# A fused AdaLN, attention and mixture-of-experts kernel: the order of GpSimd's work and of the loads, the last sums, and the partitions per indirect transfer are changed

## The edit

- GpSimd's step: the product with the gate row (`gate_proj`) and the shared one (`gate_shared`) now run when the second block of scores is done, ahead of the second norm's power and of `norm2_rows`; the power of the first norm goes to the end of the step and is taken one batch further ahead.
- VectorE's step: `shared` and `router_choice` stand together ahead of `rms`; `out_norms` comes after `rms`; `norm1_stats` (for batch s+2) and `shared_out` stand behind `norm2_apply`, ahead of `slots`.
- SyncE's queue: the nine groups of weights are no longer issued in one run; two groups follow each batch's row.
- The last batch of the final sums goes by token tile of 128 rows, each with its own semaphore, half sum, matmuls, product, addition and store.
- Indirect transfers take the first 112 partitions (`USED`) of 128.

```diff
--- before.py
+++ after.py
@@ -29,6 +29,7 @@
 HROWS = B * N + 1
 YROWS = B * N * TOPK
 PAIRS = E // 2
+USED = SLOTS + CAP
 RING = 18
 YBUF = 4
 WBUF = 16
@@ -235,6 +236,7 @@
         e_gups = [ps_s[:, i, 0:2 * F] for i in range(NBUF)]
         e_hts = [ps_s[0:F, NBUF + i, 0:P] for i in range(NBUF)]
         ysum = [ps_a, ps_b]
+        ylast = [ps_b, ps_c]
         e_dn = [ps_c[:, 0:C], ps_o[:, 0:C]]
 
         def shared_bank(b):
@@ -333,8 +335,6 @@
                 sp.dma_start(egu[:, slot, 1], wu_v[r]).then_inc(S[f"ld_quad{slot}"], 16)
                 sp.dma_start(ed[:, slot], wd_v[r]).then_inc(S[f"ld_quad{slot}"], 16)
 
-            for r in range(QUADS):
-                load_quad(r, r)
             def store_h2(b):
                 sp.wait_ge(S["w_ready"], b + 1)
                 sp.dma_start(h2_v[b], h2row[b % HBUF][:]).then_inc(S[f"st_h{b % HBUF}"], 16)
@@ -342,6 +342,8 @@
             for b in range(2, B):
                 sp.wait_ge(S["h2_ready"], b - 1)
                 load_mod(b)
+                for r in range(2 * (b - 2), min(2 * (b - 1), QUADS)):
+                    load_quad(r, r)
                 store_h2(b - 2)
             store_h2(B - 2)
             store_h2(B - 1)
@@ -356,8 +358,8 @@
 
             def load_y(b):
                 for i in range(NT):
-                    sp.dma_start(y_in[b % YBUF][:, i].rearrange("p j c -> p (j c)"), y_v[NT * b + i]
-                                 ).then_inc(S[f"ld_quad{b % YBUF}"], 16)
+                    landed = S[f"ld_modb{i}"] if b == B - 1 else S[f"ld_quad{b % YBUF}"]
+                    sp.dma_start(y_in[b % YBUF][:, i].rearrange("p j c -> p (j c)"), y_v[NT * b + i]).then_inc(landed, 16)
 
             for b in range(YBUF):
                 load_y(b)
@@ -460,19 +462,21 @@
 
             def step(s):
 
-                if s < B - 1:
-                    power(rstd1[:], ve1[:], 0, "ln1_ve", "ln1_rstd", s + 2)
-                if s >= 1:
+                if s == 0:
+                    power(rstd1[:], ve1[:], 0, "ln1_ve", "ln1_rstd", 2)
+                else:
                     power(fac[:], fin[:], 0, "f5", "f_ready", s)
                 pool.wait_ge(S["q_taken"], s + 1)
                 seen(pool, S["pv"], 2 * s)
                 g.tensor_tensor(q_lam[:], qT[:, :, T:2 * T], lam_q[:], ALU.mult).then_inc(S["qlam_ready"], 1)
-                if s >= 1:
-                    power(rstd2[:], ve2[:], 0, "ln2_ve", "ln2_rstd", s)
-                    norm2_rows(s - 1)
+                pool.wait_ge(S["sc"], 2 * s + 2)
                 gate_proj(s)
                 if s >= 1:
                     gate_shared(s - 1)
+                    power(rstd2[:], ve2[:], 0, "ln2_ve", "ln2_rstd", s)
+                    norm2_rows(s - 1)
+                if s < B - 2:
+                    power(rstd1[:], ve1[:], 0, "ln1_ve", "ln1_rstd", s + 3)
 
             pool.wait_ge(S["c_lam"], 1)
             unramp_table()
@@ -495,15 +499,15 @@
             def get(q):
                 seen(pool, S["xtp"], q + 1 - XBUF)
                 seen(pool, S["wcol_ready"], q + 1 - XBUF)
-                g.indirect_dma_start(out=xr[q % XBUF], out_offset=None, in_=h2_dram,
-                                     in_offset=bass.IndirectOffsetOnAxis(ap=tok_ix[:, q:q + 1], axis=0),
+                g.indirect_dma_start(out=xr[q % XBUF][0:USED], out_offset=None, in_=h2_dram,
+                                     in_offset=bass.IndirectOffsetOnAxis(ap=tok_ix[0:USED, q:q + 1], axis=0),
                                      bounds_check=last_row, oob_is_err=False).then_inc(S[f"ld_xr{q % XBUF}"], 16)
 
             def put(q):
                 pool.wait_ge(S["ix_ready"], 2)
                 pool.wait_ge(S["e_evac"], q + 1)
-                g.indirect_dma_start(out=y_dram, out_offset=bass.IndirectOffsetOnAxis(ap=y_ix[:, q:q + 1], axis=0),
-                                     in_=e_out[q % OBUF], in_offset=None, bounds_check=last_y,
+                g.indirect_dma_start(out=y_dram, out_offset=bass.IndirectOffsetOnAxis(ap=y_ix[0:USED, q:q + 1], axis=0),
+                                     in_=e_out[q % OBUF][0:USED], in_offset=None, bounds_check=last_y,
                                      oob_is_err=False).then_inc(S[f"st_put{q % OBUF // 2}"], 16)
 
             for q in range(AHEAD):
@@ -669,10 +673,13 @@
 
             pair_steps(pair_step)
 
-            for b in range(B):
+            for b in range(B - 1):
                 act.wait_ge(S["y_out"], b + 1)
                 a.dma_start(out_t[b], pre[:, NT * b:NT * b + NT]).then_inc(S["st_out"], 16)
-            act.wait_ge(S["st_out"], 16 * B)
+            for i in range(NT):
+                act.wait_ge(S["y_out"], B + i)
+                a.dma_start(out_t[B - 1][:, i], pre[:, NT * (B - 1) + i]).then_inc(S["st_out"], 16)
+            act.wait_ge(S["st_out"], 16 * (B - 1 + NT))
 
 
 
@@ -1020,17 +1027,15 @@
             def step(s, par, h, hp):
                 if s >= 2:
                     router_scores(s - 2)
-                if s < B - 1:
-                    norm1_stats(s + 1)
-                if s >= 2:
                     shared(s - 2)
-                if s >= 1:
-                    out_norms(s - 1, 1 - par)
-                if s >= 2:
                     router_choice(s - 2)
+                if s == 0:
+                    norm1_stats(1)
                 rms(s, par)
                 if s == 0:
                     norm1_apply(1)
+                else:
+                    out_norms(s - 1, 1 - par)
                 mask(s, 0)
                 state_block(s)
                 if s >= 1:
@@ -1042,16 +1047,17 @@
                     norm2_columns()
                 if s >= 1:
                     residual(s - 1, 1 - par)
-                if 1 <= s < B - 1:
-                    norm1_apply(s + 1)
-                if s >= 1:
+                    if s < B - 1:
+                        norm1_apply(s + 1)
                     norm2_apply(s - 1, 1 - par)
+                if s < B - 2:
+                    norm1_stats(s + 2)
+                if 2 <= s < B - 1:
+                    shared_out(s - 2, par)
                 if s >= 3:
                     add_picks(s - 3)
                 if s >= 2:
                     slots(s - 2)
-                    if s < B - 1:
-                        shared_out(s - 2, par)
 
             def norm2_apply(b, par):
                 seen(dve, S["h2_mul"], b)
@@ -1122,15 +1128,30 @@
                 v.tensor_tensor(y[:, :, 0:3], y[:, :, 0:3], y[:, :, 3:6], ALU.add).then_inc(S["y_half"], 1)
 
             half_sums(0)
-            for b in range(B):
-                if b + 1 < B:
+            def last_half(i):
+
+                y = y_in[(B - 1) % YBUF]
+                dve.wait_ge(S[f"ld_modb{i}"], 16 * (B // 2) + 16)
+                v.tensor_tensor(y[:, i, 0:3], y[:, i, 0:3], y[:, i, 3:6], ALU.add).then_inc(S["y_half"], 1)
+
+            for b in range(B - 1):
+                if b + 2 < B:
                     half_sums(b + 1)
+                else:
+                    last_half(0)
+                    last_half(1)
                 dve.wait_ge(S["y_sum"], b + 1)
                 v.tensor_tensor(ygb[b % 2][:], ysum[b % 2][:].rearrange("p (i c) -> p i c", i=NT),
                                 spread(gb_all[:, b], 1, NT), ALU.mult).then_inc(S["y_gb"], 1)
                 dve.wait_ge(S["y_gb"], b + 1)
                 v.tensor_tensor(pre[:, NT * b:NT * b + NT], ygb[b % 2][:], pre[:, NT * b:NT * b + NT],
                                 ALU.add).then_inc(S["y_out"], 1)
+            for i in range(NT):
+                row = pre[:, NT * (B - 1) + i]
+                dve.wait_ge(S["y_sum"], B + i)
+                v.tensor_tensor(z2[:, i], ylast[i][:, 0:C], gb_all[:, B - 1], ALU.mult).then_inc(S["y_gb"], 1)
+                dve.wait_ge(S["y_gb"], B + i)
+                v.tensor_tensor(row, z2[:, i], row, ALU.add).then_inc(S["y_out"], 1)
 
 
         @block.tensor
@@ -1475,13 +1496,19 @@
 
             pe.wait_ge(S["e_evac"], PAIRS)
             pe.wait_ge(S["xt_taken"], PAIRS)
-            for b in range(B):
+            for b in range(B - 1):
                 y = y_in[b % YBUF]
                 pe.wait_ge(S["y_half"], b + 1)
                 seen(pe, S["y_gb"], b - 1)
                 for i in range(NT):
                     for j in range(3):
                         last = mm.matmul(ysum[b % 2][:, C * i:C * i + C], ident[:], y[:, i, j], start=(j == 0), stop=(j == 2))
+                last.then_inc(S["y_sum"], 1)
+            pe.wait_ge(S["y_gb"], B - 2)
+            for i in range(NT):
+                pe.wait_ge(S["y_half"], B + i)
+                for j in range(3):
+                    last = mm.matmul(ylast[i][:, 0:C], ident[:], y_in[(B - 1) % YBUF][:, i, j], start=(j == 0), stop=(j == 2))
                 last.then_inc(S["y_sum"], 1)
```

## What the kernel has to compute

```python
# x: 8 x 256 x 256; mod = silu(c) @ wmod gives six rows of 256 for each batch: sa, ca, ga, sb, cb, gb
h = layernorm(x) * (1 + ca) + sa
x = x + ga * attention(h)      # 16 heads of 16, decayed linear attention in chunks of 128 tokens,
                               # weights rounded to -1, 0, 1 times a scale; two RMS norms; projection
h = layernorm(x) * (1 + cb) + sb
x = x + gb * ffn(h)

def ffn(h):                    # per token: the best 4 of 8 groups, then the best 6 of 64 experts
    w, ids = grouped_topk(h @ gate_w, bias)
    y = routed(h, w, ids)      # each expert: silu(h Wg) * (h Wu) @ Wd, hidden size 96,
                               # at most CAP = 48 rows in an expert
    return y + silu(h @ ws_gate) * (h @ ws_up) @ ws_down
```

## Where the time went without the edit

| what | value |
|---|---|
| median of 3 runs | 390.82 us (389.15 to 391.27) |
| the profiled execution, its span | 389.99 us, 388.3 us |
| busy: TensorE, VectorE, ScalarE, GpSimd | 76%, 65%, 34%, 34% |
| mean granted clock of TensorE | 0.873 of full |
| four of the later token steps (118.3 to 221.0 us) | 26.5, 24.8, 26.5 and 24.9 us; TensorE busy 22.7 to 23.3, VectorE 21.4 to 22.4 in each |
| drain of the steps, index work (221 to 257 us) | 36.0 us, granted clock 0.64 |
| expert stage (257 to 343 us) | GpSimd busy 64.9 of 86 us |
| load, sum and store of the results (343 to 388.3 us) | 45.3 us, transfers at 324 GB/s |
| last batch of it, after its rows landed | VectorE 1.76, TensorE 2.86, VectorE 0.69 and 0.69 us, then the store |

### One profiled run, no edit

How to read it: one execution, slowest core, us unless ns; L and a number is a source line. 1 busy time by engine, 2 the same in 40 slices (tenths; PEclk the granted TensorE clock), 3 DMA queues, 4 the chain that set the end, 5 groups by cost and what they waited for, 6 DMA issues and landing times.

```text
span 388.3 us, 7085 instructions
## 1 busy us (share of the span) xinstructions
PE 294.1 (76%) x2496; PEld 217.0 (56%) x2496; DVE 251.5 (65%) x924; ACT 133.3 (34%) x368; POOL 133.9 (34%) x162
## 2 busy tenths in 40 slices
PE   3499889989078789989789875269999989207754
PEld 2385777867067667768668664135555545006642
DVE  3757374889129969989698779944555545007764
ACT  4322314332504344552634524612444444200000
POOL 6220035230045205243051153037777777710000
PEclk9689998999579988999889967556999999657999
DMA  5950739999901402315014000015999982159992
GB/s 160 338 195 2 236 125 285 347 285 315 326 13 52 155 35 89 116 35 203 35 44 162 35 2 35 34 34 133 206 301 267 289 234 77 47 224 422 413 392 84
DMA packets 52707, 65.82 MB, mean 170 GB/s; under 512 B 4446, under 2 KB 47568, under 8 KB 52672
## 3 DMA queue, kind: packets, MB, share of 16 engines
q1 hardware_dynamic: 34224, 42.66, 35.1%
q10 hardware_dynamic: 15376, 15.47, 11.3%
q0 software_dynamic: 3072, 7.25, 7.2%
HBM read 46.03 MB, written 21.53 MB: 174 GB/s over the span
## 4 chain that ended last, share of the span: by engine, by line
issue 25%; PE 23%; DVE 18%; DMA 14%; SPq 9%; POOL 8%; ACT 1%; POOLq 0%; DVEq 0%
DMA egu<-y_dram 7%; PE ps_s L1458 6%; SPq L333 3%; SPq L334 2%; SPq L332 2%; POOL y_dram L505 2%; PE ps_c L1471 2%; PE ps_o L1471 2%; DMA decay<-h_dram,tok_ix 2%; POOL rstd L423 2%; PE ps_s L1465 2%; PE ps_b L1447 2%; DVE g_top L883 2%; PE ps_a L1282 1%; PE ps_b L1484 1%
## 5 line engine op out<-in xcount | busy, mean ns | idle before, releaser
L423 POOL TENSOR_TENSOR rstd<-ve,half_exp 128x2 f32<-128x2 f32 x15 | 11.1, 737 | 101.6 <-DVE ve L698 101.6
L865 DVE TENSOR_TENSOR scm<-ps_s,decay 128x2048 f32<-128x2048 f32 x16 | 36.6, 2289 | 13.2 <-PE ps_s L1301 13.2
L1282 PE MATMUL ps_a<-w_gated,oT 128*128 128x256 f32 x64 | 21.7, 498 | 20.6 <-POOL w_gated L444 15.3
L1122 DVE TENSOR_TENSOR egu<-egu 128x1536 f32<-128x1536 f32 x8 | 14.1, 1758 | 27.7 <-DMA egu<-y_dram 27.7
L1484 PE MATMUL ps_a<-egu,ident 128*128 128x256 f32 x48 | 12.8, 421 | 22.6 <-DVE egu L1122 22.6
L1458 PE MATMUL ps_s<-egu,x 128*64 128x192 f32 x256 | 29.8, 355 | 0.0
L569 ACT ACTIVATE h_both<-rise,place 128x128 bf16<-128x128 f32 x91 | 27.4, 402 | 5.4 <-DVE place L975 5.4
L1282 PEld LDWEIGHTS ps_a<-w_gated,oT 128*128 128x128 f32 x64 | 15.0, 246 | 24.4 <-POOL w_gated L444 15.8
L525 ACT ACTIVATE oT<-ps_o 128x512 f32<-128x512 f32 x8 | 4.8, 598 | 60.8 <-PE ps_o L1322 60.8
L444 POOL TENSOR_TENSOR w_gated<-w_proj,mod_b 128x512 f32<-128x512 f32 x8 | 10.1, 1264 | 41.6 <-issue 21.1
L1484 PEld LDWEIGHTS ps_a<-egu,ident 128*128 128x128 f32 x48 | 9.8, 211 | 25.7 <-issue 19.5
(11 more groups left out here) (249 smaller groups left out, 746.4 us busy)
## 6 DMA issues: line engine op xcount, KB each, us to landing
y_dram<-y_zeros ACTq DMA_DIRECT2D x8, 1536.0 KB, 5.9
egu<-y_dram SPq DMA_DIRECT2D x16, 768.0 KB, 12.2
egu<-in_L_ffn_w_gate SPq DMA_DIRECT2D x16, 384.0 KB, 9.7
egu<-in_L_ffn_w_up SPq DMA_DIRECT2D x16, 384.0 KB, 10.8
ed<-in_L_ffn_w_down SPq DMA_DIRECT2D x16, 384.0 KB, 12.0
mod_b<-mod_dram SPq DMA_DIRECT2D x8, 384.0 KB, 3.5
h_dram<-h2row SPq DMA_DIRECT2D x8, 320.0 KB, 2.3
pre<-in_L_attn_x SPq DMA_DIRECT2D x8, 256.0 KB, 6.1
```

Of the source, the lines that this page charges most:

```text
L423: g.tensor_tensor(out_, in_, half_exp[:, which], ALU.pow).then_inc(S[done], 1)
L865: v.tensor_tensor(scm[:].rearrange("p r j q t -> p (r j q t)"), ps_s[:].rearrange("p r n -> p (r n)"), decay[:].rearrange("p r j q t -> p ...
L1122: v.tensor_tensor(y[:, :, 0:3], y[:, :, 0:3], y[:, :, 3:6], ALU.add).then_inc(S["y_half"], 1)
L1282: last = mm.matmul(ps_a[:, C * i:C * i + C], oT[:, i, k], w_gated[:, k], start=(k == 0), stop=(k == KC - 1))
```

## On the chip

Change in run time: -7.4%.

The changed kernel takes 362.79 us (median of 10 runs, 359.22 to 366.75) against 390.09 us (10 runs, 388.36 to 394.22) for the kernel before on the same chip: the medians are 27.3 us apart. The ratio, 0.926 with a 95% interval of 0.922 to 0.930, some 29 us, leaves out the longer executions of the changed kernel, whose mean granted clock of TensorE was 0.888 to 0.897 against 0.900 to 0.919 in the shorter ones; the profiled one (368.60 us, span 366.9 us, clock 0.893) is among the longer.

A forecast was written before the change was run, and what follows sets the result against it. It took a load-queue stall, VectorE in the token steps and GpSimd's indirect transfers as limits. Savings of 11 + 12 + 3 + 5 + 2.5 = 33.5 us gave 357 us, range 347 to 369.

The forecast's parts named there:

- The stall: Fourth token step: TensorE idles 12.39 us behind a gate row queued after 27 weight transfers; taken off whole, about 11 us.
- The feared way to a slower kernel: Token steps: weights between the rows delay four later rows, 12.39 us apiece, ending near 405 us; slower given 0.02.
- VectorE as the limit of the steps: Token steps of 24.8 to 26.5 us: VectorE's small operations stretch beside GpSimd, some 2.5 us a step; about 12 saved.
- The forecast's own terms: Token steps: 3.2 us less in the long ones, 1.5 in the short ones, put at about 12 over the stage.
- TensorE's share of the step: Token steps: with the mask starting when its scores are there, TensorE, busy 22.7 us, bounds a step at about 23.3.
- The drain: Drain of the token stage: about 3 us less, the product ahead of the last projection being already done.
- The expert stage: GpSimd issues 64 indirect transfers, each 0.98 us plus 0.30; 112 partitions for 128 save 0.08 each, 5 us.
- The end: Final sums: summing the last batch by tile halves a chain of 1.76, 2.86 and twice 0.69 us, saving 2.5 us.

## Review

### Why the prediction was right, and where it missed

The prediction was 357 us, range 347 to 369, faster. The measured median is 362.8, 27.3 us below the kernel before, where 33.5 had been summed. The main causes are two: a stall behind the load queue, 11.6 us, and VectorE as the limit of the token steps, 2.2 us in each of four steps where TensorE has its full clock (24.85 to 22.66 us).

**The stall: right.** One batch's row of gates had stood behind 27 weight transfers, TensorE waited 12.39 us for it, and about 11 us were forecast to go. With the order of the load queue alone changed, that step went from 36.43 to 24.85 us, 11.6 us, and no other step waited for a row. The feared way to a slower kernel, a stall in each of four steps, did not come: two groups of weights fit into a step.

**VectorE as the limit of the steps: right, its size in part luck.** With the load queue alone changed, a step took 24.85 us at a granted clock of 1.00 and of 0.93 alike, so TensorE was not its limit. Moving GpSimd's two products beside the masks as well, and nothing else, took `place` from 1.19 to 0.17 us, VectorE's busy time from 22.34 to 20.91 and the full-clock step to 23.41. VectorE's own new order then took it to 22.66, with the mask waiting 0.50 us for its scores: TensorE had become the limit. With both orders and the queue, from the second mask of the second step to that of the last, 162.33 us had become 138.71, 23.6 us less, of which 11.6 are the stall and 12.0 the steps. Forecast: 11 and 12.

The luck is in how the 12.0 us are made up. Of them 8.7 are VectorE's, 2.2 in each of four steps. The other 3.3 come from the two steps of 26.5 us, which had been read as VectorE's too: in these TensorE was at half its clock between the two masks, where the step waits for it, and that cost 1.65 us each (26.48 and 26.51 against 24.85). The kernel with both orders and the queue ran these steps at the full clock. The forecast's own terms, 3.2 and 1.5 us for two steps each, make 9.4 and not 12.

The Trainium skill, in SBUF — State Buffer, section Who interferes with whom, says that a VectorE instruction with two SBUF inputs contends with a GpSimd instruction that reads SBUF, that one with at most one SBUF input outside the two-port modes does not, and that "Issue order, not op shape, decides who blocks." The traces agree. The mask, which has one input in PSUM, took 2.29 us beside GpSimd's product as it did alone. `keep`, with both inputs in SBUF, started 0.02 us after GpSimd's product of 1.28 us in the changed kernel with those two products put back behind the scaling of the experts' rows, and took 1.41 us, where 0.32 was its time in the changed kernel. `pair_key`, with a single input, was stretched too before (0.73 us against 0.17); which mode it ran in no trace here shows.

**TensorE's share of the step: missed by the clock.** One length, 23.3 us, was forecast for a step bounded by TensorE, from 22.7 us in which it was busy; these had been read at a granted clock of 0.93 to 0.94, and at 1.00 they are 21.1 to 21.2 us. There are two lengths: 22.66 us at a granted clock of 1.00, and 24.35 where it is 0.93 over the step, as half the clock holds in a part of it. Before, such a part cost a step nothing (24.85 us with it and, with the load queue alone changed, also without it) unless it fell between the two masks. In the profiled execution of the changed kernel four of the last five steps took 24.35 us, and the stretch ahead of them 27.94 instead of 23.70. So its steps, the stall included, gained 14.3 us and not 23.6. The same steps, in the kernel with 128 partitions and the last batch summed whole, showed four of 22.67 us. The typical run lies between; the best, 359.22 us, is near the 359.3 that come out, as an estimate, when the gains of those steps and of the three stretches behind them, 23.6, 2.97, 1.80 and 2.43 us, are taken from 390.1. With 20.3 us in place of the 23.6, which leaves out the clock's 3.3, the estimate is 362.6, near the median.

**The drain: right.** 3 us were forecast, because the product ahead of the last projection would be done early; 40.56 went to 37.59 us. The last projection had waited 2.35 us for its product and, after this idle time, taken 3.78 us at half the clock; now it has no wait and takes 1.97 us at the full clock. With GpSimd's two products put back in their old place in the changed kernel and nothing else, the drain was 40.56 us again.

**The expert stage: the term was too large.** GpSimd was rightly named as its limit: 64 transfers, each about 1.01 us and 0.30 between, make 84 of its 85.54 us. But 0.08 us less for each was forecast, 5 us, and the runs gave 0.02 for a gather and 0.03 to 0.04 for a scatter; the stage became 1.80 us shorter. The 0.08 had no row behind it. With 64 partitions instead of 112, in a kernel that leaves out half of the experts' rows, a gather still took 0.94 us and a scatter 0.93: most of a transfer's time on GpSimd does not depend on its partitions. The Trainium skill, in DMA: Bandwidth & Descriptors, section Anatomy of one DMA — SWDGE (gpsimd) path, says as much of generating descriptors: "You can emit a lot of descriptors before the incremental cost shows up". This trace agrees in direction, with 0.05 us of a gather for 48 partitions.

**The end: right in size.** 2.5 us were forecast for summing the last batch by token tile; from the first load of results to the end 45.23 us became 42.80, with a last half sum of 0.96 us instead of 1.76; from its start to the end of the span 8.8 us became 6.1. The forecast's arithmetic was loose: half of the chain that it named, 1.76, 2.86 and twice 0.69 us, is 3.0.

### What to carry to other kernels

A transfer that a step will need soon belongs ahead of those that nothing needs yet, of the same size here (384 KB each), and the sign of a wrong order is an engine that waits for a product whose own engine waits for that transfer. A tiny operation that takes a microsecond beside another engine's work costs its queue that much if its engine is the limit: compare its time alone with its time there, then move the other engine's work beside operations that don't meet it. Once an engine has become the limit, its clock sets the step, and a term for partitions or bytes wants a row that shows what a transfer's time depends on.

### What the runs showed of the hardware

TensorE's lower clock lasted very differently in the same stretch of nearly the same program. Stretches of the changed kernel's profiled execution, columns as above:

```profile
58.00:60.00 2.00, 2.00 (x26) 1.34 (x30) 1.71 (x9) 0.00 (x0) 0.80 (x1) 0.50 0.00 0
...
66.00:70.00 4.00, 4.00 (x10) 2.77 (x10) 2.82 (x20) 0.62 (x2) 0.00 (x0) 0.50 1.01 290
```

The same stretches of the kernel with both orders of work and 128 partitions:

```profile
58.00:60.00 2.00, 2.00 (x23) 1.14 (x22) 1.67 (x9) 0.00 (x0) 0.80 (x1) 0.50 0.00 0
62.00:64.00 2.00, 1.89 (x17) 1.70 (x15) 0.00 (x0) 2.00 (x5) 1.82 (x2) 1.00 0.02 4
```

In both, TensorE had idled in part of the stretch from 54 to 58 us (busy 3.38 of 4.00 us) and fell to 0.50 of its clock, 1.2 GHz. In one it was back at 2.4 GHz by 62 us, in the other only about 70 us, though it was busy throughout, and the step came out 4.2 us longer. Of the eight kernels traced, four show the one length of this stretch (27.9 to 28.1 us) and four the other (23.7). Why was not settled. Also unexpected: the operation that waits beside GpSimd is not a fixed one. With VectorE's new order and GpSimd's products back in their old place, they stretched `keep` (0.32 to 1.41 us) and no longer `place`: in these two kernels it was the operation that started just behind the product that paid.
